# Context projections packed by rows, ScalarE's copies in another order, and the attention result turned back by VectorE and DMA

**Trace summary.** One profiled execution on the slowest core, in us unless ns is written; L12 is line 12 of the kernel. 1 busy time (PEld: TensorE's weight loads), 2 busy tenths in 40 slices (PEclk: granted clock), 3 DMA queues, 4 the chain that ended last, 5 costly groups with the idle time before them and its releaser, 6 DMA issues.

```text
span 705.6 us, 30022 instructions
## 1 busy us (share of the span) xinstructions
PE 675.1 (96%) x12224; PEld 625.9 (89%) x12224; DVE 407.9 (58%) x942; ACT 502.4 (71%) x996; POOL 461.5 (65%) x540
## 2 busy tenths in 40 slices
PE   7989989999999999999999999999999999699997
PEld 7779989999999998898899999999999998699996
DVE  4655655555555554556555555555555555378884
ACT  5777876777777777787777777777777777476774
POOL 4666665666666666666666666666666666858782
PEclk9999999999999999999999999999999999799999
DMA  7561111111111111101111111111111111001011
GB/s 195 154 137 33 33 32 33 30 30 30 30 30 30 30 30 33 30 20 30 38 38 38 35 35 35 35 35 35 35 35 35 30 31 33 2 2 31 22 30 38
DMA packets 26024, 28.47 MB, mean 40 GB/s; under 512 B 7536, under 2 KB 16240, under 8 KB 25968
## 3 DMA queue, kind: packets, MB, share of 16 engines
q1 hardware_dynamic: 25968, 27.67, 15.9%
HBM read 8.79 MB, written 2.10 MB: 15 GB/s over the span
## 4 chain that ended last, share of the span: by engine, by line
PE 44%; DVE 18%; issue 13%; ACT 12%; POOL 9%; DVEq 1%; DMA 1%; POOLq 0%; ACTq 0%; SPq 0%
PE ring L852 9%; POOL fold L387 8%; PE ring L936 7%; DVE mx L672 6%; PE ps_m L956 5%; ACT kT L486 5%; DVE P L676 4%; PE ring L923 4%; PE ring L870 4%; PE ring L1028 4%; DVE ol L688 4%; PE ps_s L1016 3%; PE ring L1016 3%; PE ps_s L900 3%; ACT qT L486 3%
## 5 line engine op out<-in xcount | busy, mean ns | idle before, releaser
L387 POOL TENSOR_TENSOR fold<-P 128x512 f32<-128x512 f32 x64 | 83.0, 1297 | 173.1 <-ACT P L499 170.9
L397 POOL TENSOR_TENSOR P<-P,rs 128x1024 f32<-128x1024 f32 x64 | 122.2, 1910 | 2.3 <-DVE rs L683 2.3
L515 ACT ACTIVATE oh<-ring 128x512 fp32r<-128x512 f32 x128 | 69.6, 595 | 73.6 <-PE ring L936 73.4
L499 ACT ACTIVATE P<-P 128x512 f32<-128x512 f32 x128 | 80.9, 632 | 57.0 <-DVE P L676 56.7
L688 DVE TENSOR_TENSOR ol<-ring,oh 128x512 fp32r<-128x512 f32 x128 | 80.5, 671 | 52.4 <-ACT oh L515 52.3
L676 DVE TENSOR_TENSOR P<-ps_s,mx 128x512 f32<-128x512 f32 x128 | 88.5, 692 | 6.4
L681 DVE TENSOR_REDUCE sm<-fold 128x16 f32<-128x128 f32 x64 | 18.3, 286 | 124.8 <-POOL fold L387 124.8
L672 DVE TENSOR_REDUCE mx<-ps_s 128x8 f32<-128x512 f32 x128 | 87.5, 683 | 4.5 <-PE ps_s L900 3.4
L387 POOL TENSOR_TENSOR fold<-fold 128x256 f32<-128x256 f32 (+1 forms) x128 | 76.3, 596 | 10.0
L923 PE MATMUL ring<-ident,P 128*128 128x128 f32 x512 | 73.7, 278 | 7.9 <-ACT kT L486 3.3
L900 PE MATMUL ps_s<-kT,qT 64*64 64x64 f32 x4096 | 72.8, 218 | 6.5 <-issue 4.9
(11 more groups left out here) (195 smaller groups left out, 2109.5 us busy)
## 6 DMA issues: line engine op xcount, KB each, us to landing
vy<-vx SPq DMA_DIRECT2D x64, 256.0 KB, 3.8
out<-xs SPq DMA_DIRECT2D x16, 128.0 KB, 1.8
cx<-in_ctx SPq DMA_DIRECT2D x16, 96.0 KB, 3.1
raw_o<-in_L_xattn_Wo SPq DMA_DIRECT2D x8, 128.0 KB, 6.6
raw_q<-in_L_xattn_Wq SPq DMA_DIRECT2D x2, 256.0 KB, 3.9
raw_k<-in_L_xattn_Wk SPq DMA_DIRECT2D x1, 512.0 KB, 5.5
raw_v<-in_L_xattn_Wv SPq DMA_DIRECT2D x1, 512.0 KB, 6.4
wp_raw<-in_L_xattn_Wp SPq DMA_DIRECT2D x1, 512.0 KB, 10.1
```

Source lines behind the costliest of these rows:

```text
L387: pool.tensor_tensor(fold[i][:, :, :], src[:, :, 0:n], src[:, :, n:2 * n], ALU.add).then_inc(fold_done, 1)
L397: pool.tensor_tensor(v, v, rs[:, p, :].unsqueeze(2).broadcast_to([128, H, N]), ALU.mult).then_inc(p_norm, 1)
L499: act.activation(v, v, ACT.Exp, scale=SCALE).then_inc(exp_done, 1)
```

**Old kernel.**

- time, median of three runs: 707.38 us
- time of the profiled execution: 707.37 us
- its span: 705.6 us
- TensorE products busy: 675.1 us (96%)
- TensorE weight loads busy: 625.9 us (89%)
- ScalarE busy: 502.4 us (71%)
- GpSimd busy: 461.5 us (65%)
- VectorE busy: 407.9 us (58%)
- mean granted TensorE clock: 0.993

**Computes.**

```python
def _attn(xq, xc, Wq, Wk, Wv, Wo, bo):
    B, N, _ = xq.shape
    S = xc.shape[1]
    q = (xq @ Wq).reshape(B, N, HEADS, D_HEAD)
    k = (xc @ Wk).reshape(B, S, HEADS, D_HEAD)
    v = (xc @ Wv).reshape(B, S, HEADS, D_HEAD)
    scores = jnp.einsum('bnhd,bshd->bhns', q, k) * D_HEAD ** (-0.5)
    attn = jax.nn.softmax(scores, axis=-1)
    out = jnp.einsum('bhns,bshd->bnhd', attn, v).reshape(B, N, HEADS * D_HEAD)
    return out @ Wo + bo
...
x = _attn(_ln(x, g1, b1), _ln(x, g1, b1), Wq1, Wk1, Wv1, Wo1, bo1) + x
x = _attn(_ln(x, g2, b2), context, Wq2, Wk2, Wv2, Wo2, bo2) + x
x = _geglu_ff(_ln(x, g3, b3), Wp, bp, Wf, bf) + x
```

**Patch.** Three things. In cross-attention the three products of 96 rows are packed: the 128-row operands `hi` and `both` hold the 96 high rows and 32 of the rows of the third product, and the last 32 rows of that product are done apart from `ct_rest`, `k_rest` and `v_rest`, four products of 32 rows on the four quarters of the array. DMAs put the rows in place, for the weights once and for the context in each step. In all attention steps ScalarE's copies stand in another order, and VectorE makes the last key copy. The attention result is turned back by 32x32 block transposes on VectorE (`blocks`), sixteen DMAs that put the blocks in place (`rows_back`) and an add (`add_rows`); `turn_back` leaves the attention steps and stays in the feed-forward.

```diff
+        KR = 96 - 64
+
+        def low_rows(w):
+
+            return raw[w - 1][0:DC, :].bitcast(f32r).rearrange("d (i c) -> d i c", i=HP)
...
+            def rows_back(K):
+
+                sp.wait_ge(oS_done, K + 1)
+                for i in range(4):
+                    for j in range(4):
+                        sp.dma_start(yr[32 * j:32 * j + 32, :, 32 * i:32 * i + 32],
+                                     oS[32 * i:32 * i + 32, :].rearrange("b (p c) -> b p c", p=PP)
+                                     [:, :, 32 * j:32 * j + 32]).then_inc(yr_in, 16)
+
...
+            def weight_rows(w):
+
+                sp.wait_ge(w_lo, W_PLACE[1, w] + 2)
+                hi, both, low = W[1][w][0], W[1][w][1], low_rows(w)
+
+                def rows(dst, src):
+                    sp.dma_start(dst.bitcast(f32), src.bitcast(f32)).then_inc(k_rep if w == 1 else v_rep, 16)
+
+                def flat(t, r):
+                    return t[r, :, :, :].rearrange("d i r k -> d i (r k)")
+
+                rows(flat(hi, slice(DC, 128)), low[0:KR, :, :])
+                rows(flat(both, slice(DC, 128)), low[KR:2 * KR, :, :])
+                rows(flat(both, slice(0, DC)), flat(hi, slice(0, DC)))
+                for q in range(4):
+                    r = slice(KR * q, KR * q + KR)
+                    if w == 1:
+                        rows(k_rest[r, :, :], low[2 * KR:DC, 2 * q:2 * q + 2, :])
+                    else:
+                        e = q % 2
+                        rows(v_rest[r, :].rearrange("d (i c) -> d i c", i=4), low[2 * KR:DC, 4 * e:4 * e + 4, :])
+
+            def context_rows(K, buf):
+
+                sp.wait_ge(xt_hi, xt_count(K, 1))
+                hi, lo, rest = ct[buf][0], ct[buf][1], ct_rest[buf]
+
+                def rows(dst, src):
+                    sp.dma_start(dst.bitcast(f32), src.bitcast(f32)).then_inc(ct_rep[buf], 16)
+
+                rows(hi[DC:128, :], hi[0:KR, :])
+                rows(lo[DC:128, :], hi[KR:2 * KR, :])
+                for q in range(4):
+                    rows(rest[KR * q:KR * q + KR, :], hi[2 * KR:DC, :])
+
+            with sp.Fori(0, NG // 2 - 2) as i:
+                for c in range(2):
+                    swap_values(2 * i + (c + 2), c)
+                    rows_back(2 * i + c)
+            swap_values(14, 0)
+            rows_back(12)
+            weight_rows(1)
+            context_rows(16, 0)
+            swap_values(15, 1)
+            rows_back(13)
+            weight_rows(2)
             with sp.Fori(0, NG // 2 - 1) as i:
                 for c in range(2):
-                    swap_values(2 * i + (c + 2), c)
-            with sp.Fori(0, NG // 2 - 1) as i:
-                for c in range(2):
+                    context_rows(2 * i + (c + NG + 1), 1 - c)
                     load_context(2 * i + (c + 2), c, False)
                     swap_values(2 * i + (c + NG), c)
+                    rows_back(2 * i + (c + NG - 2))
+            context_rows(31, 1)
             swap_values(30, 0)
+            rows_back(28)
             swap_values(31, 1)
+            rows_back(29)
+            rows_back(30)
...
             def out_copy(K, a, src):
                 act.wait_ge(o_fill, K + 1)
-                if not (isinstance(K, int) and K == 0):
-                    act.wait_ge(fin_fill, K)
+                if a == 2:
+                    act.wait_ge(fin_fill, K - (FFK - 1))
+                elif not (isinstance(K, int) and K == 0):
+                    act.wait_ge(oS_done, K)
                 act.activation(oT[:, :], src, ACT.Identity, bias=bo_col[:, a:a + 1]).then_inc(o_out, 1)
 
             def step(J, par, a):
@@ -539,23 +615,22 @@
                 av_half(J, 0)
                 pt_copies(J, 1)
                 if known(J) < 30:
-                    qk_copies(J + 2, 0, (0,))
+                    qk_copies(J + 2, 0, (0, 1, 2))
                 if more:
                     exp(J + 1, 1, 0, 1 - par)
                 if known(J) < 30:
-                    qk_copies(J + 2, 0, (1, 2))
+                    qk_copies(J + 2, 0, (3,))
                 if more:
                     exp(J + 1, 1, 1, 1 - par)
                 if known(J) < 30:
-                    qk_copies(J + 2, 0, (3,))
-                    qk_copies(J + 2, 1)
+                    qk_copies(J + 2, 1, (0, 1, 2))
...
                 for c in pieces:
                     dve.wait_ge(w_hi, W_PLACE[a, w] + c + 1)
-                    dve.tensor_tensor(w_piece(a, w, c, 1), raw_piece(a, w, c), w_piece(a, w, c, 0).bitcast(f32),
+                    if a == 1 and w in (1, 2):
+                        dst = low_rows(w)[:, 4 * c:4 * c + 4, :].rearrange("d i (r k) -> d i r k", k=DH)
+                        if w == 2:
+                            dst = dst.rearrange("d i r k -> d (i r) k")
+                    else:
+                        dst = w_piece(a, w, c, 1)
+                    dve.tensor_tensor(dst, raw_piece(a, w, c), w_piece(a, w, c, 0).bitcast(f32),
                                       ALU.subtract).then_inc(w_lo, 1)
...
+            def score_max(K, p, h):
+
+                dve.wait_ge(s_fill, 8 * K + (4 * p + 4))
+                v = ps_s[h][:, :].rearrange("r (h s) -> r h s", s=N)
+                dve.tensor_reduce(mx[:, p, HP * h:HP * h + HP], v, AX.X, ALU.max).then_inc(mx_done, 1)
+
+            def score_sub(K, p, h, buf=0):
+
+                v = ps_s[h][:, :].rearrange("r (h s) -> r h s", s=N)
+                m = mx[:, p, HP * h:HP * h + HP]
+                dve.wait_ge(mx_done, 4 * K + (2 * p + h + 1))
+                if p == 0 and h == 0 and known(K) > 0:
+                    dve.wait_ge(pt_fill, 4 * K - 2)
+                dve.tensor_tensor(p_tile(p, buf)[:, HALF * h:HALF * h + HALF].rearrange("r (h s) -> r h s", s=N), v,
+                                  m.unsqueeze(2).broadcast_to([128, HP, N]), ALU.subtract).then_inc(s_sub, 1)
+
             def maxes(K, p, buf=0, halves=(0, 1)):
 
-                dve.wait_ge(s_fill, 8 * K + (4 * p + 4))
                 for h in halves:
-                    v = ps_s[h][:, :].rearrange("r (h s) -> r h s", s=N)
-                    m = mx[:, p, HP * h:HP * h + HP]
-                    dve.tensor_reduce(m, v, AX.X, ALU.max).then_inc(mx_done, 1)
-                    dve.wait_ge(mx_done, 4 * K + (2 * p + h + 1))
-                    if p == 0 and h == 0 and known(K) > 0:
-                        dve.wait_ge(pt_fill, 4 * K - 2)
-                    dve.tensor_tensor(p_tile(p, buf)[:, HALF * h:HALF * h + HALF].rearrange("r (h s) -> r h s", s=N), v,
-                                      m.unsqueeze(2).broadcast_to([128, HP, N]), ALU.subtract).then_inc(s_sub, 1)
+                    score_max(K, p, h)
+                    score_sub(K, p, h, buf)
+
+            def last_keys(K):
+
+                dve.wait_ge(qk_fill, 8 * K + 8)
+                dve.tensor_copy(qk[1][:, 6:8, :], ring[QK_BANK[1][3]][:, :].rearrange("d (i t) -> d i t", i=2))\
+                    .then_inc(k3_out, 1)
...
+            def blocks(K):
+
+                dve.wait_ge(o_out, K + 1)
+                if not (isinstance(K, int) and K == 0):
+                    dve.wait_ge(yr_in, 256 * K)
+                dve.transpose(oS[:, :], oT[:, :]).then_inc(oS_done, 1)
+
+            def add_rows(K, a):
+
+                dve.wait_ge(yr_in, 256 * K + 256)
+                v = pairs(K - a * NG)
+                dve.tensor_tensor(v, yr[:, :, :], v, ALU.add).then_inc(fin_add, 1)
+
...
-                    maxes(J + 1, 0, 0, (0,))
+                    score_max(J + 1, 0, 0)
                 xt_rest(J + 2, par, phase(J + 2, a), ps_m)
+                if more:
+                    score_sub(J + 1, 0, 0)
                 dve.wait_ge(ln_z, 2 * J + 6)
                 norm_stats(J + 3, phase(J + 3, a))
                 dve.wait_ge(st_done, 2 * J + 8)
                 if more:
                     maxes(J + 1, 0, 0, (1,))
                 norm_aggregate(J + 3)
+                if known(J) > 0:
+                    blocks(J - 1)
                 if more:
                     sums(J + 1, 0)
                 av_rest(J, 0)
                 if more:
                     maxes(J + 1, 1, 1 - par)
+                if known(J) < 30:
+                    last_keys(J + 2)
                 if isinstance(J, int) and J in W2_STEPS:
                     split_weight(1, W2_STEPS.index(J))
                 if known(J) > 0:
-                    fin(J - 1, phase(J - 1, a), ps_m)
+                    add_rows(J - 1, phase(J - 1, a))
                 if more:
...
-                    pe.wait_ge(fin_add, K - 3)
+                    pe.wait_ge(o_out, K - 3)
                 elif isinstance(K, int) and K > 0:
...
+                mov = xt[par]
                 if w == 0:
                     pe.wait_ge(xt_lo, K + 1)
                     if isinstance(K, int) and K in (0, A2):
                         pe.wait_ge(w_lo, W_PLACE[a, 0] + (1 if K == 0 else 2))
+                elif a == 1:
+                    context_keys(K, par)
```

(97 more changed lines are left out.)

**Predicted.** TensorE was taken to set the step's middle and ScalarE's copies its tail. Gains of 10.5, 11 and 2 us, together 23 us, less 4 us, left 19 us: 688 us predicted, range 679 to 698 us.

**Outcome.** Change in run time: +14.3%.

The changed kernel took 808.92 us (median of four runs, 806.93 to 809.36) against 707.29 us: a ratio of 1.1426, 95% interval 1.1406 to 1.1445. It is 101.6 us slower. The profiled run took 806.93 us with a span of 805.1 us.

What follows compares the result with a forecast made beforehand.

Steps and rivals of the forecast that it cites:

- the block transfers were put off the path: Each attention step: sixteen transfers, 1,024 pieces, 4.4 us over 16 engines, would fit before the sum that needs them.
- The slack: Each attention step: about 8 us between the result copy and the sum that needs it.
- The way to the other side: Issuing sixteen transfers holds VectorE beyond its slack: 1.2 us lost in 30 steps, about 724 us; slower had chance 0.09.
- The chance of 0.09 for slower: Whole kernel: the probability given to a slower result, beside 0.88 for faster and 0.03 for within 0.3%.
- The gain of the rest: Packing, ScalarE's copies and the transposes leaving TensorE: 19 us of gain expected, after 4 us taken off.
- The packed value products: Context phase: twelve 512-column products become eight plus four short ones overlapping as one; 0.7 us for 16 groups, 11 us.
- the terms of the sum: Step tail 10.5 us, value projections 11 us, keys 2 us; together 23 us before the deduction.
- tail term: End of each step: two transposes (0.22 us) and one ScalarE copy (0.62 us) go; 0.35 us over 30 steps, 10.5 us.
- late copies and weight shuffles: Late value copies and weight shuffles at the change of phase: 4 us deducted from the gain.

**Why the prediction was wrong.**

**The main cause.** The kernel lost 101.6 us because the result now goes back through sixteen small transfers in every step, one queue issues them one after another at 0.64 us each, and VectorE, which must add the result, waits for the last of them inside a closed loop of the step. From the first issue to the last landing took 11.9 us (10.15 us until the sixteenth issue began, 1.77 us more until its data had landed). Four runs show it. With the turn put back on TensorE, and the packing and copy order kept, the kernel took 707.7 us, the time of before. With four transfers of the same bytes in the same number of pieces, the blocks not put in place, it took 710.9 us; the block transposes on VectorE stayed in it, so they are not the loss. With sixteen that carried a sixteenth of the pieces it still took 794.8 us. (Both are single runs.) And with all sixteen kept but the add one step later, most steps came down to 18.0 us, as with the turn on TensorE, from an average of 21.4 us; the total was 728.4 us, the rest of its loss standing at the change of phase and in the last steps.

**The step that failed: the block transfers were put off the path.** The prediction priced them by what they move, 1,024 pieces at 69 ns over 16 engines, 4.4 us, and set that against about 8 us between the result copy and the add. The price of a transfer here is its issue, which does not depend on its size: 0.60 us for 64 pieces, 0.62 us for four and for 256. 11.9 us do not fit into 8 us, so VectorE stood 4.5 us a step (139.4 us in 31 adds). The price stood in the trace of before, outside the rows that the prediction drew on. Timeline of the issuing queue there, the two value transfers of a step:

```profile
447.00 1.24 SPq L312 DMA_DIRECT2D vy<-vx  x2
```

Sixteen issues at that rate are 9.9 us.

**The slack was judged for one step, not around the loop.** The add's wait also holds what stands behind it in VectorE's order: the softmax sums and the low rests of the attention. The output product needs those, and the next result copy and the next sixteen issues follow from it, so each step's delay starts the next step's issuing late. One round was 21.55 us and the one after it, which closed through the next softmax and the value transfers ahead of the sixteen in the queue, 19.89 us, where a step had mostly taken 18.3 to 18.7 us. TensorE's clock adds to the longer rounds: behind waits of 1.54 and 0.79 us the granted clock was 0.54 for 3.5 us, and the output product took 4.61 us, against 3.0 to 3.2 us in nearly all steps of the kernel with the turn on TensorE. Over the whole profiled run the granted clock was 0.947, against 0.986 with the turn on TensorE; as an estimate from these and the spans (5.3% of 805.1 us less 1.4% of 707.3 us) at most 33 of the 101 us are the clock's; in the stretch above it fell behind waits, so it follows from them.

**The way to the other side was named, at too low a price.** The prediction gave the issuing of sixteen transfers as the strongest way to a slower kernel, but with 1.2 us of loss a step; it was 3.15 us more a step than with the turn put back (97.6 us over 31 steps). The chance of 0.09 for slower rested on that price, which no row shown had bounded.

**The gain of the rest was overestimated too.** 19 us were expected of the packing, the copies and the transposes that leave TensorE; with the turn put back on TensorE the packing and the copies gave 0 on balance (707.74 against 707.46 us).
- The packed value products overlap, but four products of 32 rows take 0.44 us, not the 0.23 us of one. A step's values took 2.55 us against 3.01 us: 0.46 us saved, not 0.7 us.
- With the turn on TensorE, the 30 steps from the first to the last result copy, without the change of phase, gained 10.5 us in all (2.3 us in self-attention, 8.2 us in cross-attention), where the terms of the sum came to 23 us. Their direction was right, their size less than half.
- The prediction's tail term, 0.35 us a step, counted two transposes of 0.22 us that leave TensorE. Their leaving showed no gain: with four transfers a step and no transposes most steps took 17.9 to 18.1 us, and so they did with the transposes. What sets these 18 us was not tried.
- 4 us were taken off for late copies and weight shuffles; the two fixed losses were 12.6 us. 5.2 us at the start came from VectorE's new key copy standing ahead of the first softmax sums: with the turn on TensorE and that copy put behind the sums, the first result copy came at 56.3 us in place of 61.3 us, and the kernel took 701.8 us against 706.0 us for the kernel before. 7.5 us came at the change of phase, where the trace shows TensorE waiting 4.4 us for the rearranged value weights; that part was read from the trace and not tried by itself.

The Trainium skill's page "DMA: Bandwidth & Descriptors" says, under "Issuing engines are not separate DMA queues", that the time a sequencer takes to initiate a DMA is usually small relative to the DMA itself. Here it was not small: an issue took 0.60 us, against 1.77 us from its start to the landing, and as the issues follow one another the sixteenth began 10.15 us after the first; the measurement decides. The same page of the Trainium skill advises, under "Rules for kernel authors", to gather many small transfers into one large one, and to issue early and wait late; the run with four transfers and the run with the add one step later agree, at 710.9 and 728.4 us against 808.9 us.

**What to carry to other kernels.**

Count transfers before bytes: here the queue issued a transfer every 0.64 us, which made sixteen of them 10 us, with 64 pieces in each or four. A wait in an in-order engine delays all that stands behind it; follow that round to the transfer's own start, and where it closes, put the wait one step later or use fewer transfers. (Giving a part of the issues to another engine's queue was not tried here.) Where a change shortens a steady step by a few tenths of a microsecond, look at the start and the change of phase too: one copy in the wrong place there cost 5 us, half of what 30 shorter steps gave.

**What the hardware showed that was not expected.**

- An issue on the sync queue took 0.585 to 0.625 us in most cases (417 of 496) for 8 KB in 64 pieces, and 0.622 us in most cases for 0.5 KB in four; the next began 0.04 us later. In the changed kernel 38 of the 496 took 1.02 to 1.78 us, and no run here says why.
- Four products of 32 rows and 512 columns on the four quarters of the array took 0.44 us, eight of 256 columns 0.45 us (494.90 to 495.35 us in the kernel with the turn on TensorE): about 2.1 times as fast as one after another at 0.235 and 0.118 us. Of the eight, the second four began 0.23 us after the first four, so this is not a single cost ahead of them. The Trainium skill's "TensorEngine Tiling (Array Packing)", under "Theoretical Speedup", gives up to 4 times for a dimension of 32 or less; these runs stay at half of that.
